# A graph and expert network kernel: the first experts stream 489 columns, and one wait changes place

### Which function is being tuned?

```python
# graph layer: out[dst] += edge_weight * (layernorm(x) @ weight)[src], 53125 edges
x = x + _L0_gnn_ref(_layernorm(x), L0_gnn_weight, src, dst, edge_weight)
# experts: top-1 of E = 8; F = 1024; C = ceil(1.25 * 3125 / 8) = 489 rows per expert
buf = zeros((E, C, D)).at[idx, pos].set(x, mode='drop')
hmid = relu(einsum('ecd,edf->ecf', buf, w1) + b1)
ybuf = einsum('ecf,efd->ecd', hmid, w2) + b2
y = ybuf[idx, pos] * (prb * kept)
```

### Which lines change?

The hidden layer is computed for 489 columns and no longer for 512, ScalarE reads as many, and the fourth row tile of the output is computed and read for 105 rows and not for 128. The transposes, the loads and the stores keep their 512 rows. In the first block SyncE doesn't wait any more for the five writes of the norms; GpSimd waits for them ahead of its first gather in the next block.

```diff
                     sp.wait_ge(a_hn, GRP * (g + 1))
                     sp.dma_start(H0..., HN...).then_inc(h0_out, 16)
-                sp.wait_ge(h0_out, 16 * NG)
...
             @block.gpsimd
             def _(pool):
+                pool.wait_ge(h0_out, 16 * NG)
                 pool.wait_ge(t_src, 1)
...
+        rows_in_slot = lambda s: min(P, CAP - s * P)
...
-  m = nc.tensor.matmul(BANKS[2 + f % 4][:, 0:ESLOT], w1s[a][:, c, f * P:(f + 1) * P], xT[a][:, c, :],
+  m = nc.tensor.matmul(BANKS[2 + f % 4][:, 0:CAP], w1s[a][:, c, f * P:(f + 1) * P], xT[a][:, c, 0:CAP],
...
-  m = nc.tensor.matmul(BANKS[6 + s % 2][:, 0:D], hT[a][:, f, s * P:(s + 1) * P], w2s[a][:, f, :],
+  m = nc.tensor.matmul(BANKS[6 + s % 2][0:rows_in_slot(s), 0:D], hT[a][:, f, s * P:s * P + rows_in_slot(s)], w2s[a][:, f, :],
...
-  nc.scalar.activation(hT[a][:, f, :], BANKS[2 + f % 4][:, 0:ESLOT], ACT.Relu,
+  nc.scalar.activation(hT[a][:, f, 0:CAP], BANKS[2 + f % 4][:, 0:CAP], ACT.Relu,
...
-  nc.vector.tensor_tensor(ys[a][:, s:s + 1, :], BANKS[6 + s % 2][:, 0:D].unsqueeze(1), b2s[:, ds(n, 1), :],
+  rows = rows_in_slot(s)
+  nc.vector.tensor_tensor(ys[a][0:rows, s:s + 1, :], BANKS[6 + s % 2][0:rows, 0:D].unsqueeze(1), b2s[0:rows, ds(n, 1), :],
```

### What does the profiler show before the change?

How to read it: one execution, slowest core, us unless ns; L and a number is a source line. 1 busy time by engine, 2 the same in 40 slices (tenths; PEclk the granted TensorE clock), 3 DMA queues, 4 the chain that set the end, 5 groups by cost and what they waited for, 6 DMA issues and landing times. The chain is left out here.

```text
span 2179.2 us, 28047 instructions
## 1 busy us (share of the span) xinstructions
PE 1918.9 (88%) x5916; PEld 976.5 (45%) x5917; DVE 1071.5 (49%) x2331; ACT 688.3 (32%) x1176; POOL 1090.4 (50%) x1133
## 2 busy tenths in 40 slices
PE   2888899999887999698999999999969998399992
PEld 2333333333474666444333333333335656266661
DVE  4332323232350000295888888888854565344344
ACT  3343333333451222142333333333321221122220
POOL 3777777777431000253776767676721566512221
PEclk9666655555677999898999999999989999699996
DMA  5333333333434666198888888888866762122215
GB/s 159 102 103 102 102 103 101 101 101 102 158 119 163 255 258 251 57 342 283 248 246 244 245 243 245 245 245 245 244 179 182 157 168 43 42 64 64 63 58 191
DMA packets 185760, 360.86 MB, mean 166 GB/s; under 512 B 38603, under 2 KB 96287, under 8 KB 185303
## 3 DMA queue, kind: packets, MB, share of 16 engines
q0 software_dynamic: 63488, 188.31, 28.8%
q1 hardware_dynamic: 119976, 168.89, 25.2%
q10 hardware_dynamic: 2223, 2.87, 0.5%
HBM read 257.00 MB, written 76.74 MB: 153 GB/s over the span
## 5 line engine op out<-in xcount | busy, mean ns | idle before, releaser
L555 PE MATMUL banks<-SCR 128*128 128x257 f32 x832 | 474.2, 677 | 60.1 <-ACT SCR L515 45.5
L1130 POOL DMA_INDIRECT SCR<-src_proj,src_items x416 | 400.3, 962 | 195.5 <-issue 87.2
L502 POOL DMA_INDIRECT SCR<-h_rows,src_items x416 | 408.6, 982 | 159.4 <-ACT SCR L515 71.0
L1219 PE MATMUL banks<-SCR 128*128 128x512 f32 x832 | 387.2, 608 | 4.5 <-DVE SCR L1180 3.9
L555 PEld LDWEIGHTS banks<-SCR 128*128 128x128 f32 x832 | 197.4, 294 | 336.4 <-ACT SCR L515 335.6
L1164 ACT ACTIVATE SCR<-SCR 128x1024 f32<-128x1024 f32 x208 | 220.0, 1058 | 361.6 <-DVE SCR L1193 361.6
L515 ACT ACTIVATE SCR<-SCR,w_items 128x256 f32<-128x256 f32 x416 | 211.2, 509 | 321.3 <-DMA SCR<-h_rows,src_items 312.1
L541 DVE TENSOR_TENSOR BIG<-BIG,banks 64x257 f32 x208 | 87.5, 421 | 355.3 <-PE banks L555 352.1
L1193 DVE TENSOR_TENSOR SCR<-SCR,banks 128x1024 f32<-128x1024 f32 x208 | 253.8, 1220 | 14.8 <-issue 5.7
L1219 PEld LDWEIGHTS banks<-SCR 128*128 128x128 f32 x832 | 150.4, 191 | 239.1 <-issue 157.8
L1230 PE MATMUL banks<-SCR,zeros 128*64 128x512 f32 x832 | 201.4, 605 | 0.0
(11 more groups left out here) (287 smaller groups left out, 2076.3 us busy)
## 6 DMA issues: line engine op xcount, KB each, us to landing
expert_in<-zeros SPq DMA_DIRECT2D x61, 512.0 KB, 11.1
BIG<-in_L_ffn_w SPq DMA_DIRECT2D x16, 1024.0 KB, 7.9
SCR<-in_attr_t SPq DMA_DIRECT2D x104, 128.0 KB, 3.4
SCR<-dst_proj SPq DMA_DIRECT2D x104, 128.0 KB, 4.4
BIG<-zeros SPq DMA_DIRECT2D x25, 512.0 KB, 4.0
XTRA<-BIG SPq DMA_DIRECT2D x92, 128.0 KB, 4.8
BIG<-in_L_ffn_W SPq DMA_DIRECT2D x16, 512.0 KB
SCR<-expert_in SPq DMA_DIRECT2D x56, 128.0 KB, 2.0
```

What stands on the lines that cost most here:

```text
L502: nc.gpsimd.indirect_dma_start(out=rows0[:, n % R0, :], out_offset=None, in_=H0, in_offset=bass.IndirectOffsetOnAxis(ap=src_items[:, n:n + ...
L555: mm = nc.tensor.matmul(BANKS[slot][:, 0:257], S0[:, slot, t * P:(t + 1) * P], msg0[:, (slot * TPG + t) % NMSG, :], start=t == 0, stop=t = ...
L1130: nc.gpsimd.indirect_dma_start(out=f_rows[:, n % R1, :], out_offset=None, in_=PROJ, in_offset=bass.IndirectOffsetOnAxis(ap=src_items[:, n: ...
L1219: mm = nc.tensor.matmul(BANKS[t], f_cat[:, slot, t * P:(t + 1) * P], f_rhs[:, slot, :], start=True, stop=True)
```

### How long did it take before?

| what | value |
|---|---|
| time, median of 3 | 2182.61 us (2182.01 to 2184.66) |
| the profiled execution's own time | 2180.93 us |
| its span | 2179.2 us |
| mean granted TensorE clock | 0.848 |
| TensorE matmul busy | 1918.9 us (88%) |
| ScalarE busy | 688.3 us (32%) |
| VectorE busy | 1071.5 us (49%) |
| 700 to 728 us (first experts): TensorE busy, granted clock, DMA share | 28.00 us, 1.00, 0.70 |
| 865 to 890 us (last of them): the same | 25.00 us, 1.00, 0.06 |
| 31 to 37 us (end of the first block): the same | 0.00 us, 1.00, 0.52 |

### Faster or slower?

The kernel needs nearly the same time, 0.48% less.

The kernel takes 2173.93 us (median of 5, 2170.67 to 2177.74) where the kernel before takes 2182.98 us (median of 5, 2182.01 to 2184.66). The ratio is 0.9952, with a 95% interval of 0.9939 to 0.9966. The change makes the kernel faster, by 9.05 us between the medians and by 10.5 us by the ratio (7.4 to 13.3).

A forecast was written before the change was run, and what follows sets the result against it. The first block's end was taken to be on the path, gathers to pace the edge sum, TensorE to bound the first experts. 2.9 + 5.0 = 7.9 us off 2182.6, taken as 7.5, gave 2175.1 us, range 2171 to 2179.5.

The forecast's parts named there:

- the larger of the two causes: First experts, bound by TensorE: 23 columns fewer save 19.5 ns per hidden matmul, 5.0 us over 256 instructions.
- the term for the wait: End of the first block: without the wait VectorE starts the next block's tables 2.9 us sooner, moving the edge sum forward.
- The fourth tile of 105 rows gives nothing: First experts' output matmuls: they stream the same 256 columns at 218 ns each, so 105 rows for 128 save nothing.
- the next block was to begin 1.2 us after SyncE's last instruction: Between first and next block: the change of blocks takes some 1.2 us; without the wait VectorE starts at about 33.6 us.
- the new place of the wait was to cost nothing: First gather of the next block: would still start at about 38 us, the last store having landed by 35.3.
- the end of the first block is on the path: End of the first block: the last store, 3.3 us to land, lies on the path that sets the end.
- The way to a slower kernel: TensorE's clock: one more stretch of about 27 us at 1.2 GHz costs up to 27 us, about 2201 us; slower: chance 0.05.

### Why was the prediction right, and what of it was not?

The prediction was 2175.1 us, from 2171 to 2179.5: 2.9 us from the moved wait and 5.0 us from the experts, of which 7.5 us were taken to arrive. Measured were 2173.93 us beside 2182.98 us, ratio 0.9952 (0.9939 to 0.9966). The direction, the range and the larger of the two causes hold; the term for the wait was too large by 1.2 us. That the time came out so near, 1.2 us lower than predicted, is partly luck: the traced parts give 6.5 us and not 7.9, and some 2 to 4 us more that no part explains came on top.

**The main cause is the shorter hidden layer of the first experts.** TensorE bounds this stage: it waits 1.5 us in the whole stage, while the ReLU waits 163.8 us for it. From the first transpose to the stage behind it the experts take 232.5 us before and 227.7 us after, 4.8 us less, where 5.0 were predicted. An expert's 32 matmuls went from 13.90 to 13.28 us, 0.62 us for each of the seven experts that ran wholly at the high clock. The first gained only 0.47 us (16.25 to 15.78). It starts at a granted clock of 1.2 GHz, and by the distances of its weight loads the clock rose to 2.4 GHz 4.6 us after its first hidden matmul before and 4.9 us after; 0.3 us longer at half the clock cost 0.15 us. 7 x 0.62 + 0.47 is 4.8. With the expert part alone the kernel took 2177.68 us for 2184.72, ratio 0.9972 (0.9963 to 0.9981). With the cut doubled to 466 columns, which leaves out the rows beyond the 466th, the matmuls took 12.67 us and the stage lost 9.9 us. So the time of the stage goes with the columns, and nothing else bounded it down to 466.

The Trainium skill, TensorE: Matmul & The Clock Gate, Part 1, gives the start-to-start time of matmuls at the high clock as the columns divided by 2.4 GHz plus about 2.5 ns. An estimate by that, with the columns counted twice for each of the trace's two instructions of a float32 matmul and the 2.5 ns once, is 410 ns at 489 columns and 429 ns at 512. This case's trace agrees: the weight loads started 410 and 430 ns apart. With the 2.5 ns for each of the two passes the estimates would be 412.5 and 432 ns, which the trace doesn't show.

**The fourth tile of 105 rows gives nothing, as predicted.** With that part alone a matmul lasted 379 ns as with 128 rows, and the stage took 232.7 us. Its weight loads fell from 190 to 171 ns, but hide behind the matmuls. The kernel was then 0.14% slower (1.0002 to 1.0026), which no row of the stage explains.

**The step that failed is the size of the moved wait: 2.9 us predicted, 1.7 us at the first gather.** All three kernels with the moved wait give 1.7 us, counted from the end of the norms, and the traces show two costs of 0.6 us each that were put at nothing. First, the next block was to begin 1.2 us after SyncE's last instruction, as it does after the last store has landed. SyncE was done at 32.3 us and the tables (the edge tables that open the next block) started at 34.04, 1.7 us later. The difference lies in the read of the number of edge chunks that every engine makes between the blocks: VectorE's took 1.17 us in each of the three kernels with the moved wait, and 0.56 to 0.57 us in each of the five without. In the three it came while the last store was still on its way (in the whole change it ran from 32.7 to 33.9 us, and the store landed at about 35.2); in the five the store had landed. That it is the store that slows the read fits all eight traces, but wasn't tested apart. Second, the new place of the wait was to cost nothing. But GpSimd's first gather started 0.9 us after ScalarE had written its indices (38.20 to 39.09 us), and in the kernel before 0.3 us after (40.64 to 40.93). That shows in all three kernels with the moved wait (0.9 us each), and with the wait left in the first block and four more stores in it, it was 0.3 us again. The norms had landed 3 us earlier, so it wasn't the stores. With one wait ahead of the gather, the gather's own instruction holds it. With two, the wait for the indices is an instruction of its own (38.23 to 38.25 us) and the gather started 0.84 us after it. So work of GpSimd that is otherwise done while it waits seems to come after the wait; another order of the two waits, which could show that, wasn't run. 2.9 less 0.6 less 0.6 is the 1.7 us.

**That the end of the first block is on the path holds.** With the last store written and waited for four more times, the tables started 12.85 us later and the kernel took 12.9 us more (8.1 to 17.7). With the wait moved alone it gained 1.7 us, an interval from 3.9 faster to 0.7 slower: of the size that the first gather shows, but by itself not distinguishable from none.

**What stays open is 2 to 4 us.** 4.8 us in the experts and 1.7 us at the first gather are 6.5 us; the two parts alone moved the kernel by 6.1 and 1.7 us, 7.8 together. The whole change moved the median by 9.05 us and the ratio by 10.5 us (7.4 to 13.3), and when it was run again the ratio was 0.9957 (0.994 to 0.9974), that is 9.4 us (5.7 to 13.1). The first interval leaves out 6.5 us, the second holds it. In the one pair of profiles, 7.0 us apart, the stage between the edge sum and the experts was 1.4 us shorter (84.9 before, 83.4 after), and the edge sum and the part behind the experts together 1.0 us longer. But stages that the change leaves alone scatter by as much between single executions. The stage between the edge sum and the experts took from 82.8 to 85.3 us in the eight kernels, 82.8 in the one with the fourth tile alone. The time from the start of the tables to the block behind the edge sum was 547.1 us in the kernel before, 548.0 after, 549.1 with the wait alone and 550.4 us with the cut doubled. From the scatter of the second experts' rows at about 1676 us to the end of the span it was 503.2 us before, 503.9 after, 508.7 with the wait alone and 502.4 when the whole change ran again. And the kernel with the fourth tile alone was 3.1 us slower with no stage to show for it, so a difference of this size comes without a cause in the change too. The 2 to 4 us may be such scatter, or a small gain of both parts together; the runs don't say.

The way to a slower kernel that was named, one more stretch of TensorE at 1.2 GHz, didn't come: the mean granted clock was 0.847 after and 0.848 before, and the experts ran at 1.00 from 700 to 890 us in both. An expert takes 28.4 us before and 27.8 us after, where 27 were taken for it.

### What carries over to other kernels?

Where TensorE has no waits in a stage, as here, columns that hold no data cost their full time, and cutting them pays per column. Fewer rows of the fourth tile (105 and 82 for 128) paid nothing, as the streamed columns stayed. A wait at a block's end is worth what its engine ends after the others, less what the change of blocks takes anyway and what the wait costs at its new place: read the first instruction of the engine that now waits, not only the first of the block, and what the engines do between the blocks while the transfer is still on its way. A gain of a few microseconds is best read in its own stage, since the stages around it can scatter by more from run to run.

### What did the runs show of the hardware?

- An engine's read of one number between two blocks (`chunks_i`) took 1.07 to 1.17 us in the three kernels where a store of 640 KB was on its way, and 0.47 to 0.57 us in the five where it had landed.
- The first gather started 0.9 us after its indices were written where GpSimd waited for the stores too, and 0.3 us where SyncE had done so a block earlier. The three kernels with the moved wait agree to within 0.01 us. In these three the wait for the indices was an instruction of its own.
- TensorE's granted clock rose between 3.9 and 6.1 us after the first hidden matmul of the first expert, in the eight traces. Ahead of it the engine had idled for 12.3 to 12.6 us and then made eight transposes. With 512 columns its 32 matmuls took from 16.25 us (risen after 4.6 us) to 17.00 us (after 6.1 us): 1.5 us longer at half the clock cost 0.75 us.
- From the start of the tables to the block behind it the edge sum, with the same 416 gathers, took from 547.1 to 550.4 us in the profiles, and the gathers alone were busy for 408.6 us in the one and 411.7 us in the other. This is the page's line (busy us, mean ns | idle before) of the kernel before:

```profile
L502 POOL DMA_INDIRECT SCR<-h_rows,src_items x416 | 408.6, 982 | 159.4 <-ACT SCR L515 71.0
```

and of the one with the doubled cut, which doesn't touch the gathers:

```profile
L502 POOL DMA_INDIRECT SCR<-h_rows,src_items x416 | 411.7, 990 | 159.2 <-ACT SCR L515 76.8
```

  The gathers, about 8 ns longer each, make 3.1 of the 3.3 us between the two edge sums. In all eight traces the time from the first gather's start to the last one's end is 126.4 us more than their busy time.
- Two stores of 640 KB that wait for each other follow at 3.3 us (four issued in 10.23 us, the last taking about 0.36 us to issue).
